# A triangular inverse in 32x32 blocks, with output tiles cleared last and query products moved behind values and keys

### Which function is being tuned?

```python
def _chunk_gated_delta_rule(q, k, v, g, beta, chunk=64):
    q = _l2norm(q)
    k = _l2norm(k)
    ...
    g = jnp.cumsum(g.reshape(b, h, n, chunk), axis=-1)
    decay = jnp.tril(jnp.exp(jnp.tril(g[..., :, None] - g[..., None, :])))
    tri = jnp.tril(jnp.einsum('bhnck,bhndk->bhncd', k_beta, k) * decay, -1)
    eye = jnp.eye(chunk, dtype=jnp.float32)
    Tm = jsl.solve_triangular(eye + tri, jnp.broadcast_to(eye, tri.shape), lower=True)
    v_new = Tm @ v_beta
    k_cum = Tm @ (k_beta * jnp.exp(g)[..., None])

    def step(S, inp):
        q_i, k_i, v_i, kc_i, g_i, dm_i = inp
        attn = jnp.where(keep_low, q_i @ jnp.swapaxes(k_i, -1, -2) * dm_i, 0.0)
        v_n = v_i - kc_i @ S
        out = q_i * jnp.exp(g_i)[..., None] @ S + attn @ v_n
        g_last = g_i[..., -1]
        S = S * jnp.exp(g_last)[..., None, None] + jnp.einsum('bhck,bhcv->bhkv', k_i * jnp.exp(g_last[..., None] - g_i)[..., None], v_n)
        return (S, out)
    ...
x = _layernorm(x + _L0_attn_ref(x, ...))
x = _layernorm(x + _L0_ffn_ref(x, ...))
x = _layernorm(x + _L1_attn_ref(x, ...))   # projections, convolution, the delta rule above, gated norm
x = _layernorm(x + _L1_ffn_ref(x, ...))
return x
```

### What was edited?

The inverse is built as two independent 32x32 inverses per chunk up to level 4: every product of the levels, and the transposition ahead of them, takes a 32x32 diagonal block with 16 moving columns, so that there are twice as many of them. A predicated copy reads the same packed columns for both halves of a chunk. Level 5 multiplies only the block off the diagonal, with 8 products of 32 columns, writes it to the other quarter's partitions, and has plain copies of 32 partitions, two for each head on ScalarE and on VectorE. The tile Uw and its copies are gone; values and keys are multiplied with the 64-row chunks of U, the keys into two banks. These two products come before the query grams, and attention rows and query norms come after the new values on VectorE. Two more waits on them stand ahead of what writes that bank next. On GpSimd the clearing of the output tile follows the low parts of the weights and the scaling of the ternary weights.

```diff
+        BL = CK // 2
+        QUARTERS = range(P // BL)
...
+        def inner(g):
+
+            return slice(g * BL, (g + 1) * BL), slice(g % 2 * BL, (g % 2 + 1) * BL)
+
+        def diagonal(tile, t, g):
+            part, at = inner(g)
+            return tile[part, t, at]
+
+        def block_side(tile, t, g, l, bit):
+            part, at = inner(g)
+            return tile[part, t, at].rearrange("p (b s n) -> p b s n", s=2, n=1 << l)[:, :, bit, :]
+
+        def held_side(tile, t, g, l, bit):
+            return tile[g * BL:(g + 1) * BL, t, :].rearrange("p (b s n) -> p b s n", s=2, n=1 << l)[:, :, bit, :]
 
         def mask_side(m, l, bit):
             half = m[:, l, :].rearrange("p (b s n) -> p b s n", s=2, n=1 << l)[:, :, bit, :]
...
-            return b_[:, part * W // 4:(part + 1) * W // 4].rearrange("p (t b n) -> p t b n", t=TPS, n=1 << l)
-
-        def chunk_packed(b_, part, t, c, l):
-            at = part * W // 4 + t * CK // 2
-            return b_[c * CK:(c + 1) * CK, at:at + CK // 2].rearrange("p (b n) -> p b n", n=1 << l)
+            return b_[:, part * W // 8:(part + 1) * W // 8].rearrange("p (t b n) -> p t b n", t=TPS, n=1 << l)
+
+        def both(view, l):
+
+            return view.unsqueeze(2).broadcast_to([P, TPS, 2, BL >> (l + 1), 1 << l])
+
+        def block_packed(b_, part, t, g, l):
+            at = part * W // 8 + t * BL // 2
+            return b_[g * BL:(g + 1) * BL, at:at + BL // 2].rearrange("p (b n) -> p b n", n=1 << l)
+
+        def halves(view):
+            return view.rearrange("p t (k b) n -> p t k b n", k=2)
+
+        def last_packed(b_, g):
+            return b_[g * BL:(g + 1) * BL, 0:TPS * BL].rearrange("p (t n) -> p t n", t=TPS)
...
-        NTb, U, L, ZS = ([sb(f"{n}{e}", [P, TPS, CK]) for e in E2] for n in ("NTb", "U", "L", "ZS"))
-        Uw = [sb(f"Uw{e}", [P, TPS, P]) for e in E2]
+        NTb, U, L = ([sb(f"{n}{e}", [P, TPS, CK]) for e in E2] for n in ("NTb", "U", "L"))
+        ZS = [sb(f"ZS{e}", [P, TPS, BL]) for e in E2]
...
-                        clear_output(f)
                         if f in TERN_OVER:
                             for i in range(PIECES):
                                 ternary_over(TERN_OVER.index(f) * PIECES + i)
@@ -1553,6 +1572,7 @@
                             for i in range(WPARTS):
                                 pool.wait_ge(whi_done, WPARTS * f + i + 1)
                                 weights_low(i // 2, i % 2)
+                        clear_output(f)
                         query_scales(f)
...
-                                nc.scalar.copy(side(ZS[e], l, 0), packed(B_[e], 0, l)).then_inc(zs_done[e], 1)
+                                if l == LEVELS - 1:
+                                    for g in QUARTERS[1::2]:
+                                        last = nc.scalar.copy(ZS[e][g * BL:(g + 1) * BL, :, :], last_packed(B_[e], g))
+                                    last.then_inc(zs_done[e], 1)
+                                else:
+                                    nc.scalar.copy(side(ZS[e], l, 0), packed(B_[e], 0, l)).then_inc(zs_done[e], 1)
...
-                    if has(f):
-                        for e in E2:
-                            act.wait_ge(u_done[e], upper_joined(f, LEVELS - 1))
-                            for c in range(CPT):
-                                last = nc.scalar.copy(Uw[e][rows(c), :, rows(c)], U[e][rows(c), :, :])
-                            last.then_inc(u_done[e], 1)
...
-                            nc.scalar.copy(PQ[e][f % 2][:, :, :, :, :].rearrange("p t c s n -> p t (c s) n")[:, :, 0::CPT + 1, :],
-                                           tiles(A_[e]).rearrange("p t (c n) -> p t c n", c=CPT))
+                            for c, bank_ in enumerate((A_[e], B_[e])):
+                                nc.scalar.copy(PQ[e][f % 2][:, :, c, c, :], chunks(bank_))
...
-                    nc.vector.copy_predicated(side(L[e], 0, 0), mask_side(mL, 0, 0), packed(F1[e], 0, 0)).then_inc(u_done[e], 1)
+                    nc.vector.copy_predicated(halves(side(L[e], 0, 0)), halves(mask_side(mL, 0, 0)), both(packed(F1[e], 0, 0), 0)).then_inc(u_done[e], 1)
...
-                    nc.vector.copy_predicated(side(U[e], l, 1), mask_side(mU, l, 1), packed(A_[e], 0, l)).then_inc(u_done[e], 1)
+                    if l == LEVELS - 1:
+                        for g in QUARTERS[0::2]:
+                            last = nc.vector.tensor_copy(U[e][g * BL:(g + 1) * BL, :, BL:CK], last_packed(A_[e], g))
+                        last.then_inc(u_done[e], 1)
+                    else:
+                        nc.vector.copy_predicated(halves(side(U[e], l, 1)), halves(mask_side(mU, l, 1)), both(packed(A_[e], 0, l), l)).then_inc(u_done[e], 1)
...
+                    nc.vector.copy_predicated(halves(side(L[e], l, 0)), halves(mask_side(mL, l, 0)), both(packed(B_[e], 1, l), l)).then_inc(u_done[e], 1)
...
-                    if has(f):
-                        for e in E2:
-                            attention_rows(f, e)
-                            query_norms(f, e)
...
                     if has(f):
                         new_values(f, 0)
                         new_values(f, 1)
+                        for e in E2:
+                            attention_rows(f, e)
+                            query_norms(f, e)
...
+                    ge(pe, at_done[i], f)
+                    ge(pe, ssq_done[i], f)
...
-                        for c in range(CPT):
-                            last = nc.tensor.matmul(F1[e][rows(c), t * CK // 2:(t + 1) * CK // 2], NTb[e][rows(c), t, :], identc[rows(c), 0::2],
-                                                    start=True, stop=True)
+                        for g in QUARTERS:
+                            part, at = inner(g)
+                            last = nc.tensor.matmul(F1[e][part, t * BL // 2:(t + 1) * BL // 2], diagonal(NTb[e], t, g),
+                                                    identc[part, at.start:at.stop:2], start=True, stop=True)
...
+                    if i < 2:
+                        pe.wait_ge(at_done[i], PAIRS)
+                        pe.wait_ge(ssq_done[i], PAIRS)
...
                                 for t in range(TPS):
-                                    for c in range(CPT):
-                                        last = nc.tensor.matmul(chunk_packed(B_[e], 0, t, c, l), NTb[e][rows(c), t, :], chunk_side(L[e], t, c, l, 0),
-                                                                start=True, stop=True)
+                                    if l == LEVELS - 1:
+                                        for g in QUARTERS[0::2]:
+                                            last = nc.tensor.matmul(B_[e][(g + 1) * BL:(g + 2) * BL, t * BL:(t + 1) * BL], NTb[e][g * BL:(g + 1) * BL, t, BL:CK],
+                                                                    diagonal(L[e], t, g), start=True, stop=True)
+                                    else:
+                                        for g in QUARTERS:
+                                            last = nc.tensor.matmul(block_packed(B_[e], 0, t, g, l), diagonal(NTb[e], t, g), block_side(L[e], t, g, l, 0),
+                                                                    start=True, stop=True)
...
-                                    for c in range(CPT):
-                                        last = nc.tensor.matmul(chunk_packed(B_[e], 1, t, c, l), U[e][rows(c), t, :], chunk_side(ZS[e], t, c, l, 0),
+                                    for g in QUARTERS:
+                                        last = nc.tensor.matmul(block_packed(B_[e], 1, t, g, l), diagonal(U[e], t, g), held_side(ZS[e], t, g, l, 0),
                                                                 start=True, stop=True)
                                 last.then_inc(y_mm[e], 1)
...
                                 for t in range(TPS):
-                                    for c in range(CPT):
-                                        last = nc.tensor.matmul(chunk_packed(A_[e], 0, t, c, l), ZS[e][rows(c), t, :], chunk_side(U[e], t, c, l, 1),
-                                                                start=True, stop=True)
+                                    if l == LEVELS - 1:
+                                        for g in QUARTERS[1::2]:
+                                            last = nc.tensor.matmul(A_[e][(g - 1) * BL:g * BL, t * BL:(t + 1) * BL], ZS[e][g * BL:(g + 1) * BL, t, :],
+                                                                    diagonal(U[e], t, g), start=True, stop=True)
+                                    else:
+                                        for g in QUARTERS:
+                                            last = nc.tensor.matmul(block_packed(A_[e], 0, t, g, l), ZS[e][g * BL:(g + 1) * BL, t, :], block_side(U[e], t, g, l, 1),
+                                                                    start=True, stop=True)
...
+                        for e in E2:
```

(44 more changed lines are left out.)

### Where does the old version spend its time?

One profiled execution on the slowest core, in us unless ns is written; L12 is line 12 of the kernel. 1 busy time (PEld: TensorE's weight loads), 2 busy tenths in 40 slices (PEclk: granted clock), 3 DMA queues, 4 the chain that ended last, 5 costly groups with the idle time before them and its releaser, 6 DMA issues. The chain is left out here.

```text
span 509.1 us, 10634 instructions; the slowest of 8 cores (502.4 to 509.1 us)
## 1 busy us (share of the span) xinstructions
PE 417.5 (82%) x4128; PEld 333.5 (66%) x4128; DVE 334.1 (66%) x811; ACT 217.0 (43%) x509; POOL 132.4 (26%) x213
## 2 busy tenths in 40 slices
PE   5589999974998667359999997989989999965890
PEld 1347777753556556247998896869977798952560
DVE  7467877856896448245668973998459974552453
ACT  3344756532332136214276463644535444431341
POOL 5501221331001221550344219240554101011001
PEclk9599999997799768757599997999689999996796
DMA  7500000003500000522000200002000000000001
GB/s 202 153 0 2 2 0 1 2 0 80 97 0 0 0 2 2 150 67 85 3 23 1 85 4 22 2 2 86 3 0 1 3 5 1 1 1 0 0 2 41
DMA packets 18113, 14.38 MB, mean 28 GB/s; under 512 B 10336, under 2 KB 16272, under 8 KB 18064
## 3 DMA queue, kind: packets, MB, share of 16 engines
q1 hardware_dynamic: 18064, 13.71, 10.0%
HBM read 13.17 MB, written 0.54 MB: 27 GB/s over the span
## 5 line engine op out<-in xcount | busy, mean ns | idle before, releaser
L1734 DVE SCALAR_TENSOR_TENSOR gd_YK<-gd_bk,dc_cw,gd_YK 128x511 f32<-128x511 f32 (+2 forms) x48 | 35.1, 741 | 1.9 <-ACT gd_YK L1563 1.2
L2021 PE MATMUL gd_bk<-gd_xhi,dc_whi 128*128 128x512 f32 x40 | 21.1, 527 | 14.9 <-ACT gd_KK L1597 8.9
L329 ACT ACTIVATE at_PT<-at_psT 128x512 f32<-128x512 f32 x40 | 24.0, 600 | 21.4 <-PE at_psT L536 21.0
L451 DVE TENSOR_REDUCE at_nm<-at_psN 128x1 fp32r<-128x512 f32 (+2 forms) x48 | 23.0, 507 | 14.0 <-PE at_psN L520 13.5
L1675 ACT COPY gd_ZS<-gd_bk 128x128 f32<-128x128 f32 x40 | 10.7, 268 | 37.9 <-PE gd_bk L2252 37.9
L2252 PE MATMUL gd_bk<-gd_L,gd_NTb 64*64 64x32 f32 x640 | 25.7, 234 | 1.3 <-DVE gd_L L1789 1.3
L2281 PE MATMUL gd_bk<-gd_U,gd_ZS 64*64 64x32 f32 x640 | 26.3, 236 | 0.4 <-issue 0.4
L2252 PEld LDWEIGHTS gd_bk<-gd_L,gd_NTb 64*64 64x64 f32 x640 | 23.8, 153 | 3.4 <-issue 1.8
L519 PE MATMUL at_psN<-at_KZ,at_QT 128*128 128x128 f32 (+2 forms) x64 | 22.0, 402 | 4.2 <-DVE at_nm L451 2.5
L1658 ACT COPY gd_O<-gd_bk 64x128 f32<-64x128 f32 x56 | 13.4, 260 | 27.0 <-PE gd_bk L2210 26.8
L2281 PEld LDWEIGHTS gd_bk<-gd_U,gd_ZS 64*64 64x64 f32 x640 | 24.5, 156 | 0.5 <-issue 0.5
(11 more groups left out here) (409 smaller groups left out, 1212.5 us busy)
## 6 DMA issues: line engine op xcount, KB each, us to landing
dc_wh<-in_L_attn_W_qkvz SPq DMA_DIRECT2D x4, 1024.0 KB, 5.9
dc_wout<-in_L_attn_W_out SPq DMA_DIRECT2D x1, 1024.0 KB, 11.5
gd_gb<-gates SPq DMA_DIRECT2D x16, 64.0 KB, 5.1
prep<-in_L_ffn_w_fc SPq DMA_DIRECT2D x1, 1024.0 KB, 10.5
prep<-in_L_ffn_w_proj SPq DMA_DIRECT2D x1, 1024.0 KB, 10.9
prep<-in_L_ffn_w_down SPq DMA_DIRECT2D x1, 704.0 KB, 9.3
prep<-in_L_ffn_w_gate SPq DMA_DIRECT2D x1, 640.0 KB, 7.3
prep<-in_L_ffn_w_up SPq DMA_DIRECT2D x1, 640.0 KB, 9.0
```

Source lines behind the costliest of these rows:

```text
L329: nc.scalar.activation(PT[s % RPT][:, i, :], psT[n % RT][:, :], ACT.Exp).then_inc(exp_done, 1)
L451: done = nc.vector.tensor_reduce(out[:, k, col:col + 1], ps[:, c:c + (k + 1) * P], AX.X, ALU.max)
L1734: nc.vector.scalar_tensor_tensor(out[:, s:W], bank_[:, 0:W - s], cw[:, j, head(f, e), CONVK - 1 - s:CONVK - s], out[:, s:W], ALU.mult, ALU ...
L2021: ins = nc.tensor.matmul(out[:, :], w[:, k, e, col * DK:(col + 1) * DK], x[:, k, :], start=k == 0 and i == 0, stop=k == DC - 1 and i == le ...
```

### How long did it take before?

| | |
|---|---|
| time, median of 2 runs | 510.09 us (508.6 to 511.58) |
| the profiled execution | 511.04 us, span 509.1 us on the slowest core, 502.4 us on the fastest |
| TensorE busy | 417.5 us (82%), x4128 |
| VectorE busy | 334.1 us (66%), x811 |
| ScalarE busy | 217.0 us (43%) |
| GpSimd busy | 132.4 us (26%) |
| levels of pair 1, 282 to 309 us | TensorE 26.52, VectorE 22.30, ScalarE 16.38, GpSimd 8.15 us busy of 27; granted clock 1.00 |
| levels of pair 2, 338 to 370 us | TensorE 31.32, VectorE 22.84, ScalarE 16.50, GpSimd 9.60 us busy of 32; granted clock 0.84 |
| Z products (L2252) | x640 instructions, 25.7 us busy |

### Faster or slower?

Slower: a run takes 4.6% more time than it did.

The changed kernel takes 535.54 us (median of 11 runs, 530.71 to 555.8), the kernel before 510.86 us beside it (10 runs). The ratio is 1.046, with a 95% interval of 1.042 to 1.051. The profiled execution has a span of 535.3 us on its slowest core and 519.4 us on its fastest; the mean granted clock of that slowest core is 0.81, against 0.87 on the slowest core before.

A forecast was written before the change was run, and what follows sets the result against it. It took the four stages of inverse levels in the delta-rule stage to be bound by TensorE. Cheaper matmuls and the removed GpSimd wait gave 510 - 8 - 7 = 495, or 497 us after new short waits, range 482 to 520.

The forecast's parts named there:

- The price of a small matmul: Inverse levels 1 to 4 and first transposition: 15 ns an instruction, 0.96 us a group, 8 us less over 52 groups.
- The strongest way to the other side: Small matmuls in the levels overlap less, 25 ns apart: 52 groups cost 25 us, 528 us; slower by over 2% had chance 0.20.
- issue alone need not hold them: TensorE in the levels: 32-column weight loads into four tile columns start about 7 ns apart, so issue need not keep 34 ns.
- The eight microseconds of cheaper matmuls: Level products and first transposition: 0.16 us less in each of 52 groups, 8 us in all, if four small tiles overlap.
- The wait of GpSimd: Low weights held until output clearing stop TensorE's key products 6.0 us in two pairs; clearing last saves these plus about 1 us.
- an exchange of places: Products of values and keys before the query grams only swap places on a busy TensorE; no gain or loss counted.

### Why was the prediction wrong?

**The main cause.** The forecast was 497 us, in a range of 482 to 520; measured were 535.5 us. The products of the inverse's levels became twice as many matmuls, each nearly three times as fast, and TensorE ran out of instructions. It stood idle for 33.7 us in the profile of the changed kernel with nothing shown that held it back ("issue"), against 0.4 us before. With the clearing put last and the new order of values, keys and queries, but with the 64x64 products, the kernel takes 500.0 us; the 32x32 blocks cost 33 to 35 us, of which 28 us lie in the levels. Leaving out half of the small products gave 501.1 us with 8.1 us of issue idle. Putting one-column matmuls in the place of those left out, which is the same number of instructions with 10.8 us of busy time, gave 526.3 us with 39.7 us of issue idle. The same number of one-column matmuls placed in the state recurrence also cost time (527.4 us), but as work of their own (32.3 us busy), with 4.4 us of issue idle and the levels as short as without them (69 us in all, against 100). So it is the density of instructions in the levels that stops TensorE, not their number in the kernel.

**The price of a small matmul was forecast too high, and that of a large one was read too high.** The forecast took 15 ns from start to start for the small ones, 0.96 us for a group of 64. They came 11 ns apart, 0.73 us at full clock. For the large ones it took 34 ns, from the 1.12 us that a group of 32 lasts to its last end; but from the start of one group to the start of the next it was 0.96 and 1.04 us in the same rows, 30 to 33 ns. By starts alone, then, its own 15 ns would have left at most 4 of the 8 us (0.08 us in each of 52 groups). The strongest way to the other side named an array that would not overlap the small matmuls, at 25 ns each and 528 us. That time is near the measured one by luck, as the mechanism was another.

**The step that failed** is the sentence that weight loads 7 ns apart show that "issue alone need not hold them", and with it a sum that has no term for the supply of instructions. Four or eight loads in a row can start 7 ns apart and say nothing of a stream of hundreds, since so few fit within one block of instructions. In the changed kernel TensorE stops after 127 matmuls and 127 loads, one block of 256 instructions, and when it starves it resumes 3.6 to 4.0 us after it last did. That is about 30 ns for a load and a matmul together, however small they are. Sixty-four pairs of a group are then 1.9 us, not 0.96. The kernel before needed 30 to 33 ns for a pair, 3.8 to 4.2 us a block, and was just slow enough. The Trainium skill, on its page "Runtime: NRT & Kernel Launch", section "Instruction fetch mechanics", says that instructions come in 16 KiB blocks of 256 and that the sequencer fetches the next while it runs the present one. The trace agrees: 14 more transfers for 3584 more instructions of TensorE. The section also calls the cost of crossing a block mostly hidden. That holds for the kernel before, with 0.4 us; in the changed one it is 33.7 us, and the measurement decides.

**The eight microseconds of cheaper matmuls did not appear** even where most of the stops were gone. With every 32x32 product in one pass, about as many instructions as before, and everything else as in the change, it is 504.0 us, against 500.0 with the 64x64 products; 9.0 us of it are still issue idle, and small products in full, with no stops, were not run. With half of the small products the levels of pairs 1 to 3 last 16 to 18 us each, although TensorE is busy for only 12 of them, where with 64x64 products it is 16.6 to 16.8 us, all busy. The clock there is 0.66 to 0.69 instead of 1.00, and TensorE's waits for VectorE's join of L ahead of the next product are 11.6 us in all, against 1.3 us before. The forecast had named these waits and taken a part off for them, but not the clock.

**The wait of GpSimd was right.** The forecast gave 7 us to clearing the output tiles last, and alone it took the kernel from 508.6 to 500.7 us. Putting values and keys ahead of the query products was forecast as an exchange of places, and it was: 500.0 us with it.

**The sum** then misses by the term that wasn't in it: 510 less 8 of the clearing, with 28 for the levels and 6 outside them, is 536 us, where 535.5 was measured. The 28 us are less than the 33.7 us of stops, as TensorE is busy 6 us less in the levels (66.3 against 72.6 us, median of the cores); the 6 us outside the levels are not explained.

### What carries over to other kernels?

Before cutting matmuls smaller, count instructions and not only columns. A product in 32-bit floats was four instructions of 64 bytes here, and once it had run out TensorE got the next 256 instructions no sooner than about 3.6 us after the last; a stretch of several blocks at a faster pace stops, however well its tiles overlap. Look for waits on "issue" that begin in the middle of a group, and compare the transfers on the instruction queue before and after. And a stretch in which TensorE's work gets lighter may be granted a lower clock, so that part of the saved time never arrives.

### What did the runs show of the hardware that was not expected?

- When instructions run short, TensorE resumes 3.6 to 4.0 us after it last did, with a block of 256 (stops that end at 302.34 and 306.05 us, and at 313.71 and 317.29 us). Of the 17 stops 13 take 1.4 to 2.2 us; the longest take 3.8 us, and 5.3 us in the levels of pair 0.
- Small matmuls in four diagonal tiles by turns start 11 ns apart (64 in 0.73 us), but one-column matmuls in the same tile, one behind the other, 21 ns (52 in 1.09 us). The Trainium skill's page "TensorEngine Tiling (Array Packing)", section "Performance Considerations", gives a matmul about 60 cycles of overhead and says that one column takes as long as 60. That would be 25 ns at 2.4 GHz, an estimate from the page; the matmuls of one tile are near it, and those by turns are well below.
- The clock fell in the levels wherever they had the 32x32 products: 0.62 to 0.63 with 33.7 us of stops, 0.66 to 0.69 with half of the products and 8.1 us of stops, and 1.00 with the 64x64 ones. So the stops are not what brought it down, or only a small part; TensorE was busy 12 of 17 us there with half of the products, and 16.6 of 16.6 with the 64x64 ones. Lighter work and waits for the joins were not tried apart.
